# Edge gather from the resident indices, with the one-hot's column numbers and the second norm in PSUM

### What does this kernel compute?

```python
xn = layernorm(x)                                   # N = 12500, D = 256
msgs = xn[src]                                      # 200000 gathered rows
agg = segment_sum(msgs, dst, N) / maximum(counts, 1)
gnn = relu(agg @ W_l.T + b_l + xn @ W_r.T) + xn

Q, K, v = elu(xn @ Wq) + 1, elu(xn @ Wk) + 1, xn @ Wv        # linear attention, 8 heads
msg = (Q @ KV) / (Q @ K.sum(0) + eps)
msg = layernorm(msg @ Wm) * g1 + b1
h = relu(concatenate([xn, msg]) @ W1) @ W2
mix = xn + layernorm(h) * g2 + b2                   # the second norm

x = x + gnn + mix
# then a router picks 6249 nodes, which go through a feed-forward layer
```

### Which lines change?

- GpSimd's gather loop (two rounds of the ring unrolled, count registers for its waits) becomes a straight program over all 392 groups, with constant wait values. The index columns are taken straight from `srcI`; `stage`, its copies and their semaphore are gone.
- The column numbers 0 to 127 that the one-hot is compared against were an f16 tile in SBUF (`iota16`). They are now f32, written once into columns 384 to 511 of the two PSUM banks of the pairs, and the one-hot reads them from the bank chosen by `p % 2`, an offset taken at run time.
- The second norm's result is written over its input in PSUM bank BF, in place of the SBUF tile `mn2`, and DVE scales and shifts it there. ScalarE no longer waits for `m_r` before it; TensorE waits for `m_r` (DVE's last read) instead of `m_n2` (ScalarE's norm) before it writes the bank again.

```diff
--- before.py
+++ after.py
@@ -171,13 +171,11 @@
         ones = sb("ones", [P, P])
         tri = sb("tri", [P, P])
         headm = sb("headm", [P, P])
-        iota16 = sb("iota16", [P, P], f16)
         iotaf = sb("iotaf", [P, P])
         blkbase = sb("blkbase", [P, NBLK])
         pcol = sb("pcol", [P, 1])
         lastvalid = sb("lastvalid", [P, 1])
         onehot = sb("onehot", [P, 2, TPG, P], f16)
-        stage = sb("stage", [P, 2, RING, TPG], i32)
         bnd = sb("bnd", [1, 2 * NG], i32)
         kvbd = sb("kvbd", [P, 2, P])
         kshd = sb("kshd", [P, 2, HPC])
@@ -205,6 +203,7 @@
 
         ps = ctx.enter_context(nc.psum_tensor("ps", [P, 8, 512], f32))
         BA, BB, BC, BD, BE, BF, BG = range(7)
+        IOTA_AT = 384
 
         G_T = (BA, BD)
 
@@ -248,7 +247,7 @@
         grp_used = sem("grp_used")
         rows_in = [sem(f"rows_in{i}") for i in range(RING)]
         ones_set = sem("ones_set")
-        stage_set = sem("stage_set")
+        iota_ps = sem("iota_ps")
         k_x_in = [sem(f"k_x_in{i}") for i in range(3)]
         k_xn = sem("k_xn")
         k_xT_ps = sem("k_xT_ps")
@@ -349,7 +348,6 @@
         mynT = part(work, 3584, (2, SB))
         mmsg = myn = part(work, 4096, (2, D))
         mh1 = part(work, 4608, (4, SB))
-        mn2 = part(work, 6656, (2, D))
         mr = [part(work, 5632 + 512 * s, (2, D)) for s in range(2)]
 
         gr = [part(work, 512 * s, (2, D)) for s in range(4)]
@@ -585,8 +583,6 @@
                             base=DH - 1, pattern=[[DH, P // DH], [0, DH]], channel_multiplier=-1).then_inc(cst, 1)
             e.affine_select(out=lastvalid[:, :], in_=ones[:, 0:1], compare_op=ALU.is_gt, fill=0.0,
                             base=LASTROWS, pattern=[[0, 1]], channel_multiplier=-1).then_inc(cst, 1)
-            e.iota(iota16[:, :], pattern=[[1, P]], base=0, channel_multiplier=0,
-                   allow_small_or_imprecise_dtypes=True).then_inc(cst, 1)
             e.iota(iotaf[:, :], pattern=[[1, P]], base=0, channel_multiplier=0,
                    allow_small_or_imprecise_dtypes=True).then_inc(cst, 1)
             e.iota(blkbase[:, :], pattern=[[P, NBLK]], base=0, channel_multiplier=0,
@@ -607,23 +603,16 @@
             ln_sent(e, NBATCH)
             e.memset(gath[:, :, 2 * D:2 * D + 1], 1.0).then_inc(ones_set, 1)
 
-            def gather(i, h, n):
-
-                c = srcI[:, ds(RING * i, n), :] if not isinstance(i, int) else srcI[:, RING * i:RING * i + n, :]
-                e.tensor_copy(stage[:, h, 0:n, :], c).then_inc(stage_set, 1)
-                e.wait_ge(stage_set, i + 1)
-                alone(e, stood)
-                for s in range(n):
-                    if past(i, 1):
-                        e.wait_ge(grp_used, RING * (i - 1) + s + 1)
-                        alone(e, stood)
-                    for t in range(TPG):
-                        e.indirect_dma_start(
-                            out=gath[:, TPG * s + t, 0:2 * D], out_offset=None, in_=xtab[:, :],
-                            in_offset=bass.IndirectOffsetOnAxis(ap=stage[:, h, s, t:t + 1], axis=0)
-                        ).then_inc(rows_in[s], 16)
-            steps(e, lambda i, h, j: gather(i, h, RING), NG // RING, 2)
-            gather(NG // RING, NG // RING % 2, NG % RING)
+            for g in range(NG):
+                s = g % RING
+                if g >= RING:
+                    e.wait_ge(grp_used, g - RING + 1)
+                    alone(e, stood)
+                for t in range(TPG):
+                    e.indirect_dma_start(
+                        out=gath[:, TPG * s + t, 0:2 * D], out_offset=None, in_=xtab[:, :],
+                        in_offset=bass.IndirectOffsetOnAxis(ap=srcI[:, g, t:t + 1], axis=0)
+                    ).then_inc(rows_in[s], 16)
 
 
             e.wait_ge(s_idx, 1)
@@ -729,11 +718,15 @@
             e.wait_ge(bnd_found, 2)
             v.memset(vaug[:, :, :, P:P + 1], 1.0).then_inc(k_ones, 1)
 
-            e.wait_ge(cst, 11)
+            e.wait_ge(cst, 10)
             e.wait_ge(agg_zero, NBATCH)
             e.wait_ge(bnd_in, 16)
             e.wait_ge(tr_ev, CH)
 
+
+            for k in range(2):
+                v.tensor_copy(ps[:, BG + k, IOTA_AT:IOTA_AT + P], iotaf[:, :]).then_inc(iota_ps, 1)
+            e.wait_ge(iota_ps, 2)
 
             dsts = dstF[:, :, :].rearrange("p g t -> p (g t)")
             onehots = onehot[:, :, :, :].rearrange("p k t m -> p (k t) m")
@@ -743,7 +736,7 @@
                 c = dsts[:, g * TPG:(g + 1) * TPG] if isinstance(g, int) else dsts[:, ds(g * TPG, TPG)]
                 shape = [P, TPG, P]
                 v.scalar_tensor_tensor(out=onehots[:, ds(p % 2 * TPG, TPG), :],
-                                       in0=iota16[:, :].unsqueeze(1).to_broadcast(shape),
+                                       in0=ps[:, ds(BG + p % 2, 1), IOTA_AT:IOTA_AT + P].to_broadcast(shape),
                                        scalar=blkbase[:, ds(b, 1)], in1=c.unsqueeze(2).to_broadcast(shape),
                                        op0=ALU.add, op1=ALU.is_equal).then_inc(oh_ready, 1)
 
@@ -824,10 +817,11 @@
 
                 e.wait_ge(m_n2, i + 1)
                 own.at(ch)
-                own.link(v.tensor_tensor(mn2, mn2, bcast(g2_s[:, :], 2), ALU.mult))
-                own.link(v.tensor_tensor(mn2, mn2, bcast(b2_s[:, :], 2), ALU.add))
+                h2 = bank(BF)
+                own.link(v.tensor_tensor(h2, h2, bcast(g2_s[:, :], 2), ALU.mult))
+                own.link(v.tensor_tensor(h2, h2, bcast(b2_s[:, :], 2), ALU.add))
                 e.wait_ge(m_xs, i + 1)
-                v.tensor_tensor(mr[s], mn2, mr[s], ALU.add).then_inc(m_r, 1)
+                v.tensor_tensor(mr[s], h2, mr[s], ALU.add).then_inc(m_r, 1)
 
             def m_body(i, s, j):
                 g0 = KG * NSUP + MG * i
@@ -1155,9 +1149,7 @@
 
             def m_norm2(i, base):
                 e.wait_ge(m_v2, i + 1)
-                if past(i, 1):
-                    e.wait_ge(m_r, i)
-                m_normed(mn2, bank(BF), 1, base, m_n2)
+                m_normed(bank(BF), bank(BF), 1, base, m_n2)
 
             def m_body(i, s, j):
                 if past(i, 2):
@@ -1379,7 +1371,7 @@
             def m_mlp_out(i):
                 e.wait_ge(m_h1, 2 * i + 2)
                 if past(i, 1):
-                    e.wait_ge(m_n2, i)
+                    e.wait_ge(m_r, i)
                 for u in range(2):
                     for c in range(4):
                         last = t.matmul(bank(BF)[:, u, :], mh1[:, c, u * P:(u + 1) * P], w2_s[:, c, :],
```

### Where does the old version spend its time?

One profiled execution on the slowest core, in us unless ns is written; L12 is line 12 of the kernel. 1 busy time (PEld: TensorE's weight loads), 2 busy tenths in 40 slices (PEclk: granted clock), 3 DMA queues, 4 the chain that ended last, 5 costly groups with the idle time before them and its releaser, 6 DMA issues.

```text
span 3358.5 us, 51769 instructions
## 1 busy us (share of the span) xinstructions
PE 2379.4 (71%) x13208; PEld 1990.2 (59%) x13209; DVE 1464.3 (44%) x3874; ACT 954.2 (28%) x2178; POOL 1696.3 (51%) x1791
## 2 busy tenths in 40 slices
PE   0477777776676776666766676766777789817998
PEld 0366666665555555555655565555656577617998
DVE  8333334342333333333333343333343468885444
ACT  8222222221111111111111111111111169803554
POOL 2566556566566665555655656665666500003332
PEclk6688889886778887777778788888778899958999
DMA  9544445443333333333333333333333359801221
GB/s 299 176 144 142 142 133 149 135 144 119 103 106 110 111 110 104 99 110 101 108 101 99 107 108 107 106 107 100 108 107 108 94 182 311 288 17 51 66 66 49
DMA packets 230282, 413.69 MB, mean 123 GB/s; under 512 B 38273, under 2 KB 129795, under 8 KB 230126
## 3 DMA queue, kind: packets, MB, share of 16 engines
q0 software_dynamic: 81536, 224.87, 23.3%
q1 hardware_dynamic: 147774, 186.59, 16.9%
q10 hardware_dynamic: 816, 0.79, 0.1%
HBM read 315.79 MB, written 96.32 MB: 123 GB/s over the span
## 4 chain that ended last, share of the span: by engine, by line
PE 36%; another core or an unknown queue 19%; DVE 17%; issue 16%; DVEq 9%; ACT 2%; DMA 1%; POOL 0%; POOLq 0%; ACTq 0%; SPq 0%
PE ps L1501 9%; PE ps L1375 6%; PE ps L1307 5%; PE ps L1305 5%; DVEq L404 4%; PE ps L1343 3%; DVE agg L753 2%; DVE onehot L745 2%; PE ps L1385 2%; PE ps L1417 2%; DVEq L745 2%; DVE stats L811 2%; PE ps L1357 1%; DVEq L753 1%
## 5 line engine op out<-in xcount | busy, mean ns | idle before, releaser
L621 POOL DMA_INDIRECT gath_raw<-xtab,stage x1568 | 1542.5, 984 | 1023.2 <-DVEq L762 548.4
L1305 PE MATMUL ps<-gath_raw,onehot 128*128 128x256 f16 x1952 | 549.0, 311 | 483.3 <-DVE onehot L745 406.8
L745 DVE SCALAR_TENSOR_TENSOR onehot<-iota,blkbase,dstF 128x512 f16 x488 | 366.0, 750 | 500.8 <-issue 383.2
L1305 PEld LDWEIGHTS ps<-gath_raw,onehot 128*128 x1952 | 212.9, 109 | 588.1 <-issue 542.5
L1307 PE MATMUL ps<-gath_raw,onehot 128*128 128x257 f16 x1952 | 553.1, 312 | 9.8 <-issue 9.8
L753 DVE TENSOR_TENSOR agg<-agg,ps x488 | 204.6, 419 | 773.4 <-remote 562.5
L1375 PE MATMUL ps<-work,w_s 128*128 128x256 f32 x1568 | 431.9, 433 | 32.0 <-issue 31.4
L1375 PEld LDWEIGHTS ps<-work,w_s 128*128 128x128 f32 x1568 | 344.2, 226 | 96.7 <-issue 39.0
L1501 PE MATMUL ps<-split_raw 128*128 128x256 f32 x2376 | 293.9, 286 | 1.7 <-DVE split_raw L1024 1.5
L1501 PEld LDWEIGHTS ps<-split_raw 128*128 128x128 f32 x2376 | 288.9, 193 | 2.4 <-issue 1.9
L1307 PEld LDWEIGHTS ps<-gath_raw,onehot 128*128 x1952 | 214.3, 110 | 74.0 <-issue 17.1
(11 more groups left out here) (183 smaller groups left out, 3164.7 us busy)
## 6 DMA issues: line engine op xcount, KB each, us to landing
work<-x_in SPq DMA_DIRECT2D x98, 256.0 KB
gath_raw<-xtab,stage POOLq DMA_INDIRECT x1568
ff_d<-work SPq DMA_DIRECT2D x49, 512.0 KB, 3.2
agg<-x_in SPq DMA_DIRECT2D x14, 896.0 KB, 7.3
xtab<-gath_raw SPq DMA_DIRECT2D x14, 896.0 KB, 4.9
xt_d<-work SPq DMA_DIRECT2D x49, 256.0 KB
q_d<-work SPq DMA_DIRECT2D x49, 256.0 KB
work<-q_d SPq DMA_DIRECT2D x49, 256.0 KB
```

The costliest lines, as they stand in the source:

```text
L621: e.indirect_dma_start(out=gath[:, TPG * s + t, 0:2 * D], out_offset=None, in_=xtab[:, :], in_offset=bass.IndirectOffsetOnAxis(ap=stage[:, ...
L745: v.scalar_tensor_tensor(out=onehots[:, ds(p % 2 * TPG, TPG), :], in0=iota16[:, :].unsqueeze(1).to_broadcast(shape), scalar=blkbase[:, ds( ...
L1305: t.matmul(ps[:, ds(BG + p % 2, 1), 0:D], oh, gath[:, k, 0:D], start=q == 0, stop=False, skip_group_check=True)
```

### How fast was the old version?

| | |
|---|---|
| time, median of 3 (range) | 3364.02 us (3362.13 to 3372.17) |
| profiled execution, its own time | 3360.52 us |
| its span | 3358.5 us |
| PE busy | 2379.4 us (71%) |
| PE weight loads busy | 1990.2 us (59%) |
| DVE busy | 1464.3 us (44%) |
| ACT busy | 954.2 us (28%) |
| POOL busy | 1696.3 us (51%) |

### What was predicted before the run?

From 110 to 2700 us a ring of engines handing over to each other was taken to set the end. 3364 - 10 (copies) - 10 (gather delays) + 15 (register steps) = 3359 us, 8 times in 10 between 3300 and 3415 us.

### Did it help?

New time over old: 1.0064, so slower.

| | kernel before | changed kernel |
|---|---|---|
| time, median of 19 | 3364.37 us | 3384.85 us |
| ratio, 95% interval | 1 | 1.0064 [1.0042, 1.0086] |
| profiled execution, its own time | 3360.52 us | 3400.38 us |
| its span | 3358.5 us | 3398.7 us |
| PE / PE weight loads / DVE / ACT / POOL busy | 2379.4 / 1990.2 / 1464.3 / 954.2 / 1696.3 us | 2401.0 / 2000.3 / 1461.1 / 952.0 / 1621.8 us |

A forecast was written before the change was run, and what follows sets the result against it.

The forecast's parts named there:

- the 39 us taken from GpSimd: GpSimd's gather loop: removing 66 staging copies and their waits frees about 39 us, of which a quarter, 10 us, is gained.
- The stalls of the unnamed source: Source unknown to the profile, 19% of the chain: stalls fall while gathers are issued, and the same gathers remain; no term.
- 60 us of delays in GpSimd's gathers: GpSimd's 1568 gathers, mean 38 ns above median: DVE reading columns from PSUM may end this; a sixth, 10 us, gained.
- One more run-time address for each column operation: DVE's 488 column operations: one more register step of about 0.14 us, on about 107 in the chain, costs 15 us.
- The second norm was to be neutral: Second norm in PSUM: DVE operations stay at 692 ns, and the longer bank hold ends before the next columns; no cost.

### Why was the prediction wrong?

The forecast was 3359 us, no change; measured was 3384.85 us, 0.64% slower, which its range (3300 to 3415 us) held but its direction did not.

**The main cause is the gather program without staging copies.** Put back alone into the changed kernel, the 66 copies with their waits give 0.9979 of the kernel before, where the changed kernel takes 1.0064 (1.0034 when timed again). The new gather program alone costs 0.46% on the kernel before, and 0.41% on a kernel that already has columns and norm in PSUM. It is the only one of the three parts that costs time by itself. It is not the only one that costs in company: the changed kernel with its norm put back in SBUF is at 0.9997.

How the copies' absence costs time is argued and not shown. Each time the copies go or come, a source that the profile cannot name grows or shrinks in the chain of work that ended last: 628 to 694 us with the gather program alone, 672 to 803 us on top of the columns, 725 to 800 us on top of columns and norm, and back from 812 to 694 us with the copies restored. Its long pieces are stalls in which DVE and ScalarE wait for work that TensorE, by the profile, finished up to 10.5 us earlier in the one looked at. DVE's additions have 100 such waits of over 3 us in the changed kernel, and 91 end in a stretch of over 2 us without a gather, in which GpSimd has run out of free ring slots; none contains such a stretch. But the size of the source does not follow the time: gather program and columns together have 803 us of it and lose nothing, the columns alone have more of it than the kernel before (672 us) and are 0.7% faster. And with the gather program alone it does not grow in the M stage, the second of the two loops that the pairs are woven into (25.3% of the chain from 850 to 2750 us, 25.1% before), where it does in the changed kernel (34.3%).

**The step that failed: of the 39 us taken from GpSimd, which has slack, a quarter, 10 us, was to reach the end as a gain.** GpSimd did become shorter, by 74 us, and turned it into waiting for DVE (548 to 663 us). But GpSimd had been taken for an engine that only supplies rows, whose slack is free to be taken out. Without its copies the kernel is slower: about 15 us of cost in place of 10 us of gain, so the sign was wrong.

**The stalls of the unnamed source were taken as unchanged, as the same gathers are still issued: wrong.** The number of gathers is the same, 1568, but the unnamed source grew by 184 us in the chain, and it held the largest single share that the forecast left out of the sum. Only part of that reaches the end, 20 us in the median, since other steps leave the chain as it grows.

**60 us of delays in GpSimd's gathers were to end with DVE's columns in PSUM, and 10 us of it to show: the mechanism was right.** The mean gather fell from 984 to 945 ns in the changed kernel (1482 us in all in place of 1542), from 984 to 954 with the columns moved alone, and hardly (980) with the gather program alone. The Trainium skill, page "SBUF — State Buffer", section "SBUF: two separate sides", has DVE and GpSimd take turns at one pair of ports, whole instruction by whole instruction, when DVE has two inputs in SBUF and GpSimd reads SBUF too, as a gather here reads its indices; this trace agrees in direction, at 39 ns a gather on average. What this alone is worth at the end was not separated.

**One more run-time address for each column operation was to cost 15 us: outdone by what was not seen.** The steps are there: 1342 register steps in place of 976 (the forecast counted 854 of them and missed 122 shorter ones), 153 us of DVE's sequencer in place of 110. But with the column numbers moved to PSUM alone the kernel took 3340.12 us against 3359.26, 0.7% less. DVE's sequencer had stood 22 times for 3.1 us, 68 us in all, as its loop over the M stage branched back, beside packets of the instruction queue; with the columns in PSUM this never happens (26 such packets instead of 136). The stall was in the trace before, as 3.4 to 3.5 us of "issue" ahead of the register loads in the chain, and was not read.

**The second norm was to be neutral: right by itself** (1.0009 with it alone; its operations take 697 to 700 ns in place of 692), but not shown to be so with the other parts.

**Open.** The three parts measured alone multiply to 0.9984, and the whole is at 1.0034 to 1.0064: 0.5 to 0.8% come from their being together, as much as the loss itself. Some of it may be the chips, as the parts were not all timed on the same one. The columns alone gain 0.71%, and with either the gather program (0.9997) or the norm (0.9993) beside them this gain is gone; on top of gather program and columns the norm seems to cost 0.4 to 0.7%, though alone it costs nothing. Gather program and norm without the columns were not timed together. Why TensorE's results arrive late is open as well, and so is what the copies do about it: with them put back 91 of 95 such waits still end in a stretch of over 2 us without a gather. A break of 2.3 us ahead of every third group gave 1.0519, but 103 of these 129 breaks came just behind a wait for a ring slot, when TensorE's work had been noticed, so they did not test whether a break ends such a wait; 0.2 us ahead of every gather of the changed kernel gave 0.9991, and why is not shown.

### What carries over to other kernels?

An engine with slack is not always free to be made faster: look at what it does to others while it runs. Here the test was cheap: with GpSimd's copies given back, or 0.2 us put ahead of each gather, the changed kernel is 0.4 to 0.8% faster. When several engines come out of a wait within a fraction of a microsecond of each other, and the one that they wait for finished long ago by the profile, count that time and see what it moves with before calling it constant. Before a pause is taken as a test of a wait, look in the trace whether it falls inside one. And read what stands as "issue" at the turn of a loop, which can be a load of instructions.

### What did the runs show of the hardware that was not expected?

- Two engines at once waited 10.5 and 11.6 us for work that TensorE had finished by the profile, while indirect gathers ran. The chain has 50 pieces of over 5 us of this source in the M stage of the kernel before and 64 in the changed one. The source as a whole has 628 to 866 us of each chain.
- Most such waits lasted until gathers paused by themselves: 68 of 78 waits of over 3 us before the change, and 91 of 100 after it, end in a gather-free stretch of over 2 us, and none contains one.
- DVE's loop of two M steps lost 3.1 us at each of 22 turns (68 to 73 us) in three kernels and nothing in the seven others, for a difference of one operand's place.
- The same 300 to 340 us of extra GpSimd time made the changed kernel 0.4 to 0.7% faster in pieces of 0.2 us, and 4.5% slower in pieces of 2.3 us, most of which fell just behind a wait for a ring slot.
- The kernel before differed by 1.6% between chips (3359 and 3414 us), more than twice what the change does.
